# A spectral convolution on one core: inverse transforms in float32 on small TensorE tiles instead of bfloat16 parts

### What does this kernel compute?

```python
B, H, W, C = (16, 256, 256, 64)
M1, M2 = (20, 20)
kernel = kernel_real + 1j * kernel_imag                    # (20, 20, 64, 64)
fft = jnp.fft.rfftn(points, axes=(1, 2))
idx1 = jnp.concatenate([jnp.arange(H - M1 // 2, H), jnp.arange(0, M1 // 2)])
modes = fft[:, idx1, :M2, :]
modes = jnp.einsum('xyij,bxyj->bxyi', kernel, modes)
spec = jnp.zeros((B, H, W // 2 + 1, C), dtype=fft.dtype)
spec = spec.at[:, idx1, :M2, :].set(modes)
ifft = jnp.fft.irfftn(spec, s=(H, W), axes=(1, 2))
return ifft + points @ w_lin.T + points
```

### What does the change do?

The inverse transforms work in float32 on the values themselves, with no bfloat16 parts. The row spectrum is kept in four classes of w, 32 partitions apart. `inverse_w` uses tiles of 64 x 32 (16 products of 64 columns), and `inverse_h` tiles of 32 x 64 (8 products of 512 columns, into all four output banks). GpSimd copies the rows of two tiles into `rows_now`, and two small pieces of the spectrum for each group; there are 16 groups per image, one per tile, and 16 of them are made ahead. Transposes of x use four banks, 0 to 3, the outputs banks 4 to 7. In mixing the kernel is the stationary operand and the modes move; the modes with both signs come from wider tables (80 columns in place of 40) of the forward stage; GpSimd copies them for each slab, VectorE combines straight from PSUM, and a combined row is spread by four transposes. The x loads of stage three no longer wait for the end of mixing.

```diff
+            def mix(q, c):
...
+                for kx in range(KX):
+                    for half in range(2):
+                        last = pe.matmul(bank[MIX_BANKS[buf]][half * C:(half + 1) * C, kx * NB:(kx + 1) * NB],
+                                         lbuf[buf][:, kx * C:(kx + 1) * C],
+                                         sub(mstat[buf], kx * 2 * NB + half * BH, [[NB, 2], [1, BH]]),
+                                         start=True, stop=True, tile_position=(0, half * C))
...
+            def spread(c):
+                pe.wait_ge(ysum_in, c + 1)
+                for row in range(1 if isinstance(c, int) and c == 0 else 2):
+                    wait(pe, (s_act, s_dve)[row], c - row)
+                    for i in range(BH // 2):
+                        at = (row * BH + 2 * i) * HALF
+                        last = pe.transpose(bank[S_BANKS[row]][0:PAIR, i * P:(i + 1) * P],
+                                            yrow[:, at:at + PAIR], ident[:])
...
+            def copy_group(n, v, image, odd, after):
...
+                    src = sub(spec[HALF * odd:HALF * odd + MODES, :], image * (ROWS * C) + 4 * v + 2 * r,
+                              [[1, 2], [C, ROWS]])
+                    dst = sub(copies[HALF * r:HALF * r + MODES, :, :], v % 2 * HALF, [[CLASS, 2], [1, ROWS]])
...
+            def inverse_w(v, first_bank):
+                for cc in range(2):
+                    for g in range(4):
+                        for r in range(2):
+                            last = pe.matmul(bank[first_bank + r][CLASS * g:CLASS * g + ROWS,
+                                                                  cc * WCLASS:(cc + 1) * WCLASS],
+                                             copies[HALF * r:HALF * r + MODES, v % 2, CLASS * cc:CLASS * cc + ROWS],
+                                             inv_w[HALF * r:HALF * r + MODES, g * WCLASS:(g + 1) * WCLASS],
+                                             start=True, stop=True, skip_group_check=True,
+                                             tile_position=(HALF * r, CLASS * g))
+                last.then_inc(iw_done, 1)
+            def inverse_h(t):
+                hh, par = t % 2, t // 2
+                for g in range(4):
+                    rows = slice(CLASS * g, CLASS * g + ROWS)
+                    for half in range(2):
+                        last = pe.matmul(bank[4 + g][half * C:(half + 1) * C, :],
+                                         inv_h[rows, hh, half * C:(half + 1) * C], rows_now[rows, par, :],
+                                         start=True, stop=False, skip_group_check=True,
+                                         tile_position=(CLASS * g, half * C))
+                last.then_inc(now_used, 1)
...
+            def quarter(Q):
                 for t in range(4):
...
+                    pe.wait_ge(x_in[SLOTS - SLOTS_3 + t], 16 * (Q + 2 * NB + 1))
+                    pe.wait_ge(b_in, 4 * Q + t + GROUPS)
+                    for half in range(3):
+                        turn_x(Q, t, half)
+                    pe.wait_ge(added, 4 * (4 * Q + t) + 1)
+                    pe.wait_ge(now_in, 2 * Q + t // 2 + 1)
+                    pe.wait_ge(copies_in, 2 * (4 * Q + t + GROUPS + 1))
+                    turn_x(Q, t, 3)
+                    inverse_h(t)
                     pe.wait_ge(xt_in, 4 * (4 * Q + t) + 4)
+                    pe.nop(nofuse=True)
+                    inverse_w(t, 0)
+                    linear(0)
+                    linear(1)
...
+            def take_group(n, v, odd, first_bank):
+                dve.wait_ge(iw_done, n + 1)
+                src = sub(bank[first_bank][0:ROWSPEC, :], 0, [[UNIT, 2], [1, 2 * WCLASS]])
+                dst = sub(rows_all[0:ROWSPEC, :], odd * WCLASS * C + v * 4 * WCLASS, [[2 * WCLASS, 2], [1, 2 * WCLASS]])
+                dve.tensor_copy(dst, src).then_inc(b_in, 1)
...
+            with dve.Fori(0, QUARTERS * NB) as Q:
                 for t in range(4):
...
+                    take_group(n, 4 * (Q % QUARTERS) + t, (Q // QUARTERS + 1) % 2, 0)
+                    for s in range(2):
+                        for r in range(2):
+                            add_x(Q, t, s, r)
```

More of the change, by code:

```diff
@@ L105, in stage_two @@
             offset += words
-            assert offset <= SLOTS * TILE
+            assert offset <= (SLOTS - SLOTS_3) * TILE
             return ring[:, offset - words:offset]
-        YW = PAIRS * P
+        MW = KX * 2 * NB
         kbuf = [stage_two(2 * KN) for _ in range(2)]
         lbuf = [stage_two(KX * C) for _ in range(2)]
[L112 to L136, removed]
+        mstat = [stage_two(MW) for _ in range(2)]
+        yrow = stage_two(2 * BH * HALF)
+        yplus = stage_two(KX * NB)
+        held = sb("held", [P, 2 * KP * MW], F32)
+        modes = held[:]
+        rows_all = held[:, 0:2 * WCLASS * C]
+        spec = sb("spec", [P, BH * ROWS * C], F32)
+        hrow = spec[:, 0:16 * W]
+        hcol = spec[:, 16 * W:16 * W + 2 * ROWS * C]
+        xt = sb("xt", [P, 4, UNIT], F32)
+        copies = sb("copies", [PAIR, 2, HALF], F32)
+        rows_now = sb("rows_now", [P, 2, UNIT], F32)
+        credit = sb("credit", [P, 4], F32)
         dft_h_in = sem("dft_h_in")
         tables_in = sem("tables_in")
-        cast_in = sem("cast_in")
+        inv_in = sem("inv_in")
         w_zeroed = sem("w_zeroed")
@@ L211, in put_kernels, with put_spread, put_modes @@
             return copy(lbuf[buf][:, UNIT * j:UNIT * j + n], bank[K_BANKS[j]][:, 0:n])
-        def put_spread(copy, c, i):
-            row, odd, bh = i // 4, i // 2 % 2, i % 2
+        def put_spread(copy, c, row):
             ky = (0, 10)[c] if isinstance(c, int) and c < 2 else c - 1
[L216 to L243, removed]
+            src = bank[S_BANKS[row]][0:PAIR, :].rearrange("p (i e c) -> p i e c", e=2, c=C)
+            return copy(sub(spec[0:PAIR, :], (ky + 10 * row) * C,
+                            [[ROWS * C, BH // 2], [BH // 2 * ROWS * C, 2], [1, C]]), src)
+        def put_modes(copy, b, part):
+            k0, n = (0, 6) if part == 0 else (6, KP - 6)
+            src = bank[6 + part][:, 0:n * 2 * MODES].rearrange("p (k r s x) -> p k r s x", r=2, s=2, x=KX)
+            dst = modes.rearrange("p (s k x r b) -> p s k r x b", s=2, k=KP, r=2, b=NB)
+            for s in range(2):
+                last = copy(dst[:, s, k0:k0 + n, :, :, bass.ds(b, 1)].rearrange("p k r x b -> p k r (x b)"),
+                            src[:, :, :, s])
+            return last
         block = ctx.enter_context(nc.Block())
@@ L255, in _ @@
                 load(0, j)
-            for dst, src in ((ident, t_id), (dft_w, t_w), (part, t_part)):
+            for dst, src in ((ident, t_id), (dft_w, t_w)):
                 sp.dma_start(dst[:], src).then_inc(tables_in, 16)
@@ L325, in _ @@
             pool.memset(w_nat[:], 0.0).then_inc(w_zeroed, 1)
-            for dst, src in ((sel, t_sel), (inv_w, t_iw), (inv_h, t_ih)):
-                pool.dma_start(dst[:], src).then_inc(cast_in, 16)
+            pool.memset(copies[:], 0.0)
+            pool.memset(credit[:, 0:1], 0.0).then_inc(now_used, 3)
             pool.wait_ge(h_done, NB * (TILES // 2))
[L329 to L344, removed]
@@ L346, in inverse, with stationary @@
-            def inverse(b):
-                for m in range(GROUPS):
-                    group(copy_six, b, m + GROUPS)
-            for n in range(GROUPS):
[L351 to L356, removed]
+            pool.memset(yrow, 0.0).then_inc(zeroed, 1)
+            pool.wait_ge(modes_in, 2 * NB)
+            def stationary(q, buf, at):
+                wait(pool, mix_done, q - 1)
+                pool.tensor_copy(mstat[buf], modes[:, bass.ds(at * MW, MW)]).then_inc(mstat_in, 1)
@@ new lines, in rows_of, with inverse @@
+            def rows_of(m, wq, par):
+                pool.wait_ge(now_used, 2 * m + 1)
+                pool.wait_ge(copies_in, 2 * GROUPS + 4 * m)
+                pool.nop(nofuse=True)
+                src = sub(rows_all[0:ROWSPEC, :], par * WCLASS * C + wq * UW, [[WCLASS, C], [1, UW]])
+                dst = sub(rows_now[0:ROWSPEC, :, :], wq % 2 * UNIT, [[UW, C], [1, UW]])
+                pool.tensor_copy(dst, src).then_inc(now_in, 1)
+            def inverse(b, par, image, last=False):
+                pool.wait_ge(b_in, (b + 1) * GROUPS)
+                for wq in range(TILES // 2):
+                    m = b * (TILES // 2) + wq
+                    rows_of(m, wq, par)
+                    if last:
+                        if wq == 0:
+                            pool.memset(credit[:, 1:2], 0.0).then_inc(copies_in, 2 * GROUPS)
+                        continue
+                    for v in range(2 * wq, 2 * wq + 2):
+                        n = (b + 1) * GROUPS + v
+                        copy_group(n, v, image, 1 - par, (now_in, m + 1) if v % 2 == 0 else (copies_in, 2 * n))
@@ L359, in _ @@
+            for n in range(GROUPS):
```

(119 more changed lines are left out.)

489 lines of the change are left out of this document (111 added, 378 removed).

### Where does the old version spend its time?

How to read it: one execution, slowest core, us unless ns; L and a number is a source line. 1 busy time by engine, 2 the same in 40 slices (tenths; PEclk the granted TensorE clock), 3 DMA queues, 4 the chain that set the end, 5 groups by cost and what they waited for, 6 DMA issues and landing times.

```text
span 2380.9 us, 114870 instructions
## 1 busy us (share of the span) xinstructions
PE 2050.8 (86%) x47589; PEld 1512.9 (64%) x47589; DVE 1472.2 (62%) x2311; ACT 1433.3 (60%) x2501; POOL 567.1 (24%) x525
## 2 busy tenths in 40 slices
PE   5766766666766679999999999999999999999978
PEld 1323333333355447888888888888888888888766
DVE  0010000000057877888888888888888888888844
ACT  2232323333378766777777777777777777777733
POOL 0000000000000363333333333333333333333300
PEclk8899898989888679999999999999999999999999
DMA  9999999999944228999999999999999999999978
GB/s 394 420 421 420 420 420 420 420 421 420 364 100 97 76 90 310 361 360 362 358 363 361 362 357 363 361 361 358 359 364 360 360 360 362 363 358 360 363 289 332
DMA packets 163647, 819.70 MB, mean 344 GB/s; under 512 B 64786, under 2 KB 65292, under 8 KB 65292
## 3 DMA queue, kind: packets, MB, share of 16 engines
q1 hardware_dynamic: 163164, 818.76, 91.4%
q0 software_dynamic: 432, 0.21, 0.1%
HBM read 550.69 MB, written 268.44 MB: 344 GB/s over the span
## 4 chain that ended last, share of the span: by engine, by line
PE 73%; DMA 16%; ACT 4%; issue 3%; DVE 3%; SPq 1%; ACTq 0%; DVEq 0%; POOL 0%; POOLq 0%
PE bank L563 22%; PE bank L525 22%; DMA ring<-in_x 16%; PE bank L553 9%; PE bank L534 9%; PE bank L388 6%; PE bank L421 2%; PE bank L404 2%; DVE brest L892 1%; ACT ring L231 1%; DVE ring L898 1%; PE bank L373 1%; PE bank L477 1%; ACT spec L218 1%; ACT xt L721 0%
## 5 line engine op out<-in xcount | busy, mean ns | idle before, releaser
L344 POOL COPY copies<-spec 124x504 bf16 (+1 forms) x512 | 555.2, 1114 | 1044.4 <-PE bank L534 894.6
L721 ACT COPY xt<-bank 128x512 f32<-128x512 f32 x1024 | 551.0, 588 | 335.7 <-PE bank L525 335.6
L907 DVE TENSOR_TENSOR ring<-bank,ring 128x512 f32<-128x512 f32 x1024 | 635.9, 683 | 66.5 <-PE bank L563 66.4
L525 PE MATMUL bank<-ident,ring 128*128 128x128 f32 x4096 | 569.6, 282 | 21.8 <-issue 17.3
L563 PEld LDWEIGHTS bank<-w_two,xt 64*64 64x64 f32 x32768 | 502.7, 135 | 102.8 <-issue 102.8
L563 PE MATMUL bank<-w_two,xt 64*64 64x64 f32 x32768 | 539.1, 220 | 9.2 <-issue 9.0
L525 PEld LDWEIGHTS bank<-ident,ring 128*128 128x128 f32 x4096 | 437.7, 141 | 137.5 <-ACT xt L721 76.0
L892 DVE SCALAR_TENSOR_TENSOR brest<-b,part,bank 126x512 f32<-126x512 bf16 x512 | 361.5, 745 | 185.0 <-ACT b L726 181.7
L388 PE MATMUL bank<-ring,dft_h 128*32 128x512 f32 x2048 | 303.6, 728 | 192.2 <-DMA ring<-in_x 158.6
L200 DVE COPY spec<-bank 128x336 f32<-128x336 f32 x64 | 47.7, 745 | 606.8 <-PE bank L404 601.7
L731 ACT CAST b<-brest 126x512 bf16<-126x512 f32 x512 | 317.0, 619 | 92.9 <-DVE brest L892 83.5
(11 more groups left out here) (46 smaller groups left out, 641.7 us busy)
## 6 DMA issues: line engine op xcount, KB each, us to landing
ring<-in_x SPq DMA_DIRECT2D x512, 1024.0 KB, 8.7
out_y<-ring SPq DMA_DIRECT2D x256, 1024.0 KB, 4.8
ring<-in_k_re SPq DMA_DIRECT2D x20, 320.0 KB, 3.9
ring<-in_k_im SPq DMA_DIRECT2D x20, 320.0 KB, 4.8
dft_w<-in_t_w SPq DMA_DIRECT2D x1, 160.0 KB
inv_w<-in_t_iw POOLq DMA_DIRECT2D x1, 124.0 KB, 8.4
ident<-in_t_id SPq DMA_DIRECT2D x1, 64.0 KB
inv_h<-in_t_ih POOLq DMA_DIRECT2D x1, 63.0 KB, 10.7
```

What stands on the lines that cost most here:

```text
L344: pool.tensor_copy(dst, src).then_inc(copies_in, 1)
L525: last = pe.transpose(bank[half][:, P * q:P * (q + 1)], ring[:, at:at + P], ident[:])
L721: act.copy(xt[:, s % 2, half * UNIT:(half + 1) * UNIT], bank[half][:]).then_inc(xt_in, 1)
L907: dve.tensor_tensor(x_unit, sub(bank[2 + 2 * (s % 2) + r][:], 0, [[1, UW], [UW, C]]), x_unit, ALU.add).then_inc(added, 1)
```

### What were the times without the change?

| | |
|---|---|
| time, median of 3 runs | 2387.53 us (2383.26 to 2388.72) |
| the profiled execution's own time / its span | 2382.74 / 2380.9 us |
| TensorE busy | 2050.8 us (86%) |
| VectorE / ScalarE / GpSimd busy | 1472.2 / 1433.3 / 567.1 us |
| HBM read / written | 550.69 / 268.44 MB |
| chain that ended last | TensorE 73%, DMA 16%, ScalarE 4% |
| 650 to 700 us (mixing) | DMA 89 GB/s, TensorE busy 33.48 of 50 us |
| 800 to 850 us | DMA 85 GB/s, granted clock 0.50, GpSimd busy 40.45 of 50 us |
| 850 to 900 us | DMA 143 GB/s, TensorE busy 39.95 of 50 us |

### What happened to the run time?

Faster: a run takes 3.7% less time than it did.

The changed kernel took 2299.09 us (median of 4 runs, 2296.01 to 2306.28) against 2388.12 us for the kernel before (4 runs, 2383.26 to 2398.28). The ratio is 0.963, with a 95% interval of 0.9613 to 0.9647: 89 us, or 3.7%, faster. Its profiled execution took 2296.01 us, with a span of 2294.2 us.

A forecast was written before the change was run, and what follows sets the result against it. The prediction held the inverse stage nearly full on TensorE and DMA, with a closed loop setting 5.9 us per tile. Its sum was 2387 + 25 - 30 - 47 - 15 = 2320 us, range 2250 to 2410.

The forecast's parts named there:

- the two places of the gain: Mixing, 30 us won, and the groups made ahead of the tile loop, 47 us won.
- mixing: Stage between forward and inverse: less splitting, turning and spreading, but doubled mixing products; about 160 us becomes 130, 30 won.
- the tiles: Inverse stage: 5.80 us per tile becomes 5.9, 25 us lost over 256 tiles.
- the groups ahead: Before the tile loop: 34 groups, some 62 us, become 16 groups, about 15 us; 47 us won.
- the early loads: First x tiles of the inverse stage are loaded during mixing: another 15 us won.
- this price of a step: In mixing: about 11.5 us per step, 10 steps and a start of 15 us, making 130 us.
- the loop: Inverse tile: adds, handovers, last transposes, row product, w product and first half of linear products close a 5.86 us chain.
- 256 x 0.1 = 25 us lost: Inverse stage: loss from taking 5.9 us per tile where the kernel before takes 5.80.
- The feared way: Inverse row products at half rate add 0.95 us per tile, 243 us less hiding, about 2480 us; slower overall 0.22.

### Why the prediction held, and where its sum was off

**Outcome.** The prediction said 2320 us, 2250 to 2410; measured were 2299.09 us. The direction and the two places of the gain held, but every term of the sum was off: mixing gave 21 us more than said and the tiles cost 20 us less, while the groups ahead gave 11 us less and the early loads 9 to 15 us less. These errors partly cancel, so that the sum came within 21 us is partly luck.

**Main cause.** The kernel got 89 us faster because its first tile is done 91 us sooner, not because tiles got faster. 51.2 us come from mixing (144.8 to 93.6 us), where TensorE had been idle for 54.3 us, 41.6 of them in wait for ScalarE's copies of the turned kernels, while ScalarE (115.8 us busy) and VectorE (106.8 us) passed each row to and fro; the changed kernel does not wait there. In the kernel before with three of these burdens taken away (splitting, stationary copies, half of the spreading) mixing took 104.8 us, at a granted clock of 0.85 against 0.83, and the kernel 53.3 us less. What gave the last 11.2 us (104.8 to 93.6) was not tried; the new form of the products, the dropped turn of the mixed modes and a granted clock of 0.94 all differ there. Another 36.4 us come from the groups made ahead of the first tile (50.9 to 14.5 us); with 16 of the 34 groups left out the kernel before took 23.2 us less. By these traces 18 groups fewer at 1.50 us (50.9 / 34) are 27 us, and the other 9 us are that a group now takes 0.91 us (14.5 / 16). The same groups with unchanged code took 59.8 and 59.5 us in two other traces, so this share is known to some 9 us only.

**Mixing: right place, term too small.** Said were 160 us before and 130 after (10 steps of 11.5 us and a start of 15), 30 us won; measured were 144.8 and 93.6, 51.2 won. A step (from one turn of a slab's kernel at 701.92 us to the second next at 710.69) takes 8.8 us, and with 10 of them only 5.6 us are left for the rest. The step that failed is this price of a step, for which no row was given: with the waits gone TensorE is busy 86.60 of 93.60 us. The mixing products themselves became dearer, not cheaper: 1600 instructions, 52.3 us, where 800 took 20.7. That was paid by the spreading (33.9 us of small products became 11.9 us of transposes) and the dropped turn of the mixed modes (10.6 us). No single burden was the brake: without the splitting the kernel before was 15.0 us faster, with the copies on GpSimd 8.9 us, and with all three burdens gone 53.3 us. With half of the spreading alone it was 9.4 us slower, but that run also had GpSimd clear the unused half in one piece of 18.02 us; two small operations of VectorE beside it took 18.43 us in place of 0.56, and TensorE waited 17.96 us for them. Without that, half of the spreading would be worth 8 to 9 us (an estimate).

**Groups ahead: right place, term too large.** Said were 62 us before and 15 after, 47 won; measured 50.9 and 14.5, 36.4 won. The 62 us were sized from GpSimd's mean copy with waits added; in the trace the groups follow each other every 1.50 us, no slower than the copies themselves (1503 ns). In two runs whose groups were unchanged they took 59.8 and 59.5 us, with copies of 1049 and 1041 ns and VectorE's second operation at 1054 and 1047 ns in place of 745.

**Early x loads: the term was wrong.** Said were 15 us more. But the loads had always been hidden behind the groups ahead. From the first transpose of x to the first store it was 9.3 us before (859.8 to 869.1) and 9.8 after (768.05 to 777.8). With the loads put back behind mixing, the changed kernel took 2304.87 us, 5.8 us more. In its trace the groups were stretched from 14.5 to 19.1 us, with TensorE standing on nothing but its own instruction stream ("issue") for up to 3.27 us while the loads were in flight. The Trainium skill, "Runtime: NRT & Kernel Launch", section "Instruction fetch mechanics", says that an engine's sequencer fetches its next block of instructions over a DMA queue of its own while it executes the current one. The groups ahead are straight code without a branch, and the queue for instructions moved 5 packets (0.08 MB) from 755 to 785 us. The waits would agree with such a fetch arriving late beside 4 MB of x, but no run here isolates it.

**Tile time: the loop was right, the sum around it was not.** The prediction closed a loop of four adds, handovers, last transposes, row product, w product and first half of the linear products, to 5.86 us per tile. Measured were 5.88 us (400 / 68), against 5.80 (400 / 69). Two of its terms were small: the row products hold TensorE for 1.05 us, from their start to that of the next product, where 0.95 was said, and the last four transposes for 0.58 where 0.48 was said. The 16 transposes were put at 1.9 us a tile, while their row gives 151.7 / 69, which is 2.2. The timeline of the changed kernel shows it: start, length, engine, line, and in brackets the idle time and its releaser.

```profile
1506.46 1.11 PE L500 MATMUL banks<-rows_now,inv_h 21*64 21x512 f32 x16
...
1507.51 0.45 PE L486 MATMUL banks<-inv_w,copies 40*21 40x64 f32 x32
...
1507.88 2.10 PE L514 MATMUL banks<-w_two,xt 64*64 64x64 f32 x128
...
1509.11 2.49 DVE L697 TENSOR_TENSOR ring<-banks,ring 128x512 f32<-128x512 f32 x4 [0.38 <-PE banks L514]
1510.10 1.29 PEld L478 LDWEIGHTS banks<-ident,ring 128*128 128x128 f32 x12 [0.27 <-issue]
1510.11 1.52 PE L478 MATMUL banks<-ident,ring 128*128 128x128 f32 x12
...
1511.82 0.65 PE L478 MATMUL banks<-ident,ring 128*128 128x128 f32 x4 [0.19 <-DVE ring L697]
...
1512.40 1.11 PE L500 MATMUL banks<-rows_now,inv_h 21*64 21x512 f32 x16
```

The adds (L697) start when half of the linear products (L514) are done, and the last four transposes (L478) and the row products (L500) wait until they end. Three runs of the changed kernel bear it out. With each x load of this stage cut to an eighth the time stayed, 2295.5 us, at a DMA share of 0.55. With half of the linear products left out ahead of the adds it fell to 2211.3 us. With the same work left out behind the start of the adds it stayed at 2294.6 us. What failed is the step "256 x 0.1 = 25 us lost": from first to last store only 4.6 us were lost. In the steady part the loss was there: 213 tiles of the kernel before, from the store at 999.8 us to that at 2238.2, took 5.814 us each, and 210 of the changed one, from 998.8 to 2236.9 us, took 5.896, which over all tiles is 21 us. But the kernel before was slower at both edges of its tile loop, where its code is unrolled and TensorE stood still, as in these two places of its timeline:

```profile
883.57 0.57 PE L563 MATMUL bank<-w_two,xt 64*64 64x64 f32 x23 [3.59 <-issue]
```

```profile
2264.28 1.11 PE L525 MATMUL bank<-ident,ring 128*128 128x128 f32 x4 [3.14 <-issue]
```

Its 20 tiles up to 999.8 us and its 22 after 2238.2 us took 269.1 us. At 5.814 us each they would take 244.2: 25 us that the prediction had not seen, and TensorE's waits on "issue" in these two stretches add up to 21 us. The changed kernel, which runs all its tiles in one loop, lost 9 us in the same way (36 tiles in the 221.0 us up to 998.8 us). The difference of 16 us is what took the loss of 21 us down to 4.6. That the loop's form is the cause was not tried.

**The feared way did not come.** The prediction's way to a slower kernel was that the eight small-tile row products would run at half rate, 1.9 us in place of 0.95. Their sixteen instructions of 613 ns on average take 1.11 us together, so some nine are in flight at any time. The Trainium skill, "TensorEngine Tiling (Array Packing)", section "Available Configurations", lists eight tiles in the 32 x 64 form, and the trace agrees.

### What carries over to other kernels?

When two engines lose half of their work and the tile time does not move, look for the loop that is closed by waits on buffers, and test it by taking the same work away once inside and once outside: 88 us and 4 us here. Look at the stages between the long streams too: the 196 us of mixing and groups ahead were 8% of the span and gave the whole gain. Where two engines pass rows to each other, remove burdens together as well as alone, and read each stage and not only the whole time: two removals here made mixing 13.7 and 10.6 us shorter while the stage behind it became 9 us longer in the same traces. And price what a test adds: one removal looked like a loss of 9.4 us because of a clearing that held the stage for 18.

### What did the runs show that was not expected?

- Three removals in mixing that gave 15.0, 8.9 and -9.4 us alone gave 53.3 us together. The loss of 9.4 us goes with the clearing that this run added; the rest of the gap is explained only in part.
- Two sign changes of VectorE on 64x320 values took 18.43 us beside a clearing by GpSimd of 18.02 us, and 0.56 us without it. In the groups ahead, the same code had GpSimd's copies at 1503 ns and VectorE's second operation at 745 ns in some traces, and 1049 and 1054 ns in others, with the stage 9 us longer.
- Four loads of 1 MB, asked for just before a short stage of small instructions, stretched it from 14.5 to 19.1 us, with TensorE standing on nothing but "issue" for up to 3.27 us.
- With full loads and stores the changed kernel's tile could be brought to 5.56 us at 378 GB/s (DMA share 0.99), but 0.98 was also shown at 355 GB/s, where the queues did not set the time: a share near 1 alone did not say that they were the limit.
